# Two cross-attention layers on one core: inverse deviations by exp(-ln(v)/2) and a Newton step, the eighth score pair right behind the seventh, the first attention rounded ahead of the weights

## The chip, the cores and the metric

The kernel runs on one core of a Trainium2 chip. The metric is the device time of one execution in microseconds. A core has a matrix engine (TensorE, PE in the profile; PEld are its weight loads), a vector engine (VectorE, DVE), an engine for activation functions (ScalarE, ACT), a general engine (GpSimd, POOL) and one that issues transfers (SyncE, SP). Each runs its own list of instructions in order; between them stand semaphores.

## The reference

A batch of 4 sequences of 1024 tokens, 256 wide, passes two cross-attention blocks over a context of 64 tokens, 16 heads of 16 each. Both layer norms are computed with the deviation of each token.

```python
# block 0
query, key, value = heads(x @ Wq.T + bq), heads(ctx @ Wk.T + bk), heads(ctx @ Wv.T + bv)
attn = softmax(where(mask, -inf, query @ key.T * scale))
x = x + merge(attn @ value) @ Wo.T + bo
x = (x - mu) / sqrt(var + 1e-5) * gamma + beta
# block 1
Q, K, V = heads(x @ Wq.T + bq), heads(ctx @ Wk.T + bk), heads(ctx @ Wv.T + bv)
sim = softmax(where(causal, Q @ K.T / 4, -1e9))
a = layer_norm(merge(sim @ V) + x)          # (x - mu) * rsqrt(var + 1e-5) * g + b
out = gelu(a @ W1.T + b1) @ W2.T + b2 + a
```

## The kernel before

The 4096 tokens are cut into 8 tiles of 512. Everything lies transposed: 256 features are two chunks of 128 partitions, tokens run along the free dimension, so a tile of a layer's state is 128 x 1024 (two chunks of 512). Products that must be precise are made from a high part (rounded to the matrix engine's format, `_hi`, by ScalarE or GpSimd) and a low part (`_lo`, the rest, by VectorE or GpSimd): hi x hi, hi x lo, lo x hi, three multiplications in a row (L464 to L466, L457 to L459).

The work is a pipeline over tiles with four stages. A step holds up to four tiles at once, named in every engine's `step`: `tx` in attention of block 0, `ty` in attention of block 1, `tv` in the first half of the feed-forward part (w1, gelu), `to` in its second half (w2, output); `tn` is the tile that is loaded next. The first three steps are written out, four more are two rounds of a loop of two steps, then the last full step and three draining ones are written out again. In the first step only `tx` is there, in the second `tx` and `ty`, from the third on `tv`, from the fourth on `to`. The order on each engine is the order of the code; nothing is planned by a scheduler.

The places that the change touches:

- **Scores and sums of attention** (TensorE, `attention`, `scores_pair`, `values`). The 16 heads are scored in eight pairs, `psS` taking two pairs in turn (L610, then the mask by L614 or L616). ScalarE takes the exponential of each (L943, `probs`). After pairs 0 to 3 come the weighted sums and the sums of `probs` of the first half into `psP` (`values(l, t, 0)`, L626 and L629, which stand in the code behind pair 5), and behind pair 7 those of the second half into `psF`. In steps with `ty` and `tv`, half products of block 1's queries (`q1_half`) are put between the pairs (`woven`).
- **Reciprocals** (ScalarE, L957 and L959, `reciprocals`). The sums of `probs` are inverted as exp(-ln(sum)), and VectorE refines the result in a Newton step and multiplies it into the attention (`normalise`, L1161 to L1165).
- **The deviation** (ScalarE `deviation` L963, VectorE `inverse_deviation` L1174 and `normal` L1178). TensorE brings the variance into a half of `psF` (L700), ScalarE takes the square root of variance plus epsilon into `sd` (for block 0 the tile is named `sqsum`, for block 1 `zsum`), VectorE takes the reciprocal and multiplies it into the centred state: `n`. ScalarE rounds `n` to `n_hi` (L971, `normal_hi`), VectorE makes `n_lo` (L1183), and TensorE multiplies both with the next weights. `psF` is also where the transposes of the maxima (`turn_max`, L596) and the second half's sums go, so these wait until the variance has been read.
- **Function tables.** ScalarE's functions come in sets, and a set is loaded by `preload_act_table_set`: before, `sqrt_and_others` for the deviation, `natural_log_exp_and_others` for attention, `gelu_and_others` for the feed-forward part.
- **The first step.** ScalarE rounds three weights there (`weights_1`: wq1 L893, w1 L897, w2 L900) and then the attention of the first tile (L1040: `att_hi`, kept in `q_hi`). VectorE makes the low part (L1272: `att_lo`, kept in `q_lo`), TensorE the output projection, then sums for folded biases (`folds`, L493), then the queries of the second tile (`q0`). On VectorE all low parts of the weights and the folded biases stand behind `att_lo`; `q0` waits for them. GpSimd splits the next tile's x meanwhile (`x_hi` L1288, `x_lo` L1295).

## Time and profile before

| | before |
|---|---|
| median of 3 runs (576.84 to 578.3) | 577.39 us |
| the profiled execution: its time, its span | 576.2 us, 574.1 us |
| mean granted TensorE clock | 0.955 |
| TensorE busy (share of the span) | 510.6 us (89%) |
| VectorE busy | 321.9 us (56%) |
| ScalarE busy | 326.3 us (57%) |
| GpSimd busy | 197.4 us (34%) |

The span goes from the first to the last instruction; 2.1 us of the time lie around it. The chain that ended last is put down to TensorE for 39%, to nothing visible for 25%, to GpSimd for 15%, and to each other engine for 8% or less. A full step takes some 59 us: GpSimd's first instruction on the next x starts at 175.19, 233.81, 293.55 and 352.19 us. The first step ends near 75 us, the second near 130, and draining begins near 478.

### The profile page before, as it was taken

To read this page: it belongs to the slowest core of one execution; us is meant where nothing else is said; L and a number is where in the kernel's file an instruction comes from. 1 tells how busy PE (TensorE), PEld (TensorE's weight loads), DVE (VectorE), ACT (ScalarE), POOL (GpSimd) and SP (SyncE) were. 2 spreads that over 40 slices of the span, in tenths; PEclk is the share of its full clock that TensorE was granted. 3 is DMA by queue.
4 is the path that set the end of the run, shared out by engine and by line. 5 is a ranking of instruction groups with operands and counts; after the bars stand their busy time and mean duration, and the time that the engine had idled before them with its cause. 6 is when DMAs were issued, how large, how long until landed. Compare 5 with 4: busy or idle time off the path is not lost.

```text
span 574.1 us, 7015 instructions
## 1 busy us (share of the span) xinstructions
PE 510.6 (89%) x2288; PEld 333.4 (58%) x2288; DVE 321.9 (56%) x395; ACT 326.3 (57%) x479; POOL 197.4 (34%) x161
## 2 busy tenths in 40 slices
PE   2987779686899999999999999999999998868997
PEld 1644644342476657666676567665766584524776
DVE  2522564629771977187827872797369734864320
ACT  1236235272788368835883588448854785326571
POOL 5320200042056214641363337511833162003753
PEclk9999688697999999999999999999999998978999
DMA  9770051506040615051405250423024220140010
GB/s 271 223 178 0 1 114 50 126 1 148 1 111 3 162 39 124 4 148 38 111 2 113 85 115 11 93 92 89 23 55 107 63 51 1 38 110 1 1 38 37
DMA packets 38528, 42.75 MB, mean 74 GB/s; under 512 B 17763, under 2 KB 21349, under 8 KB 38502
## 3 DMA queue, kind: packets, MB, share of 16 engines
q1 hardware_dynamic: 36244, 41.89, 28.6%
q10 hardware_dynamic: 2258, 0.54, 0.4%
q8 instruction: 14, 0.23, 0.2%
q14 instruction: 12, 0.10, 0.1%
HBM read 11.74 MB, written 5.24 MB: 30 GB/s over the span
## 4 chain that ended last, share of the span: by engine, by line
PE 39%; issue 25%; POOL 15%; DVE 8%; ACT 7%; SPq 3%; DMA 3%; ACTq 0%; POOLq 0%; DVEq 0%
POOL h_lo L1357 6%; PE psP L457 3%; PE psS L610 3%; PE psP L459 3%; PE psP L458 3%; PE psA L464 3%; PE psA L465 2%; PE psA L466 2%; PE psS L581 2%; PE psF L626 2%; PE psP L626 2%; PE psF L629 2%; SPq L352 2%; POOL x_lo L1295 2%; POOL zsum L1346 2%
## 5 line engine op out<-in xcount | busy, mean ns | idle before, releaser
L1357 POOL TENSOR_TENSOR h_lo<-h_f,h_hi 128x512 fp32r<-128x512 f32 x64 | 86.8, 1369 | 165.1 <-ACT h_hi L924 164.8
L943 ACT ACTIVATE probs<-psS 128x512 f32<-128x512 f32 x128 | 72.2, 595 | 39.8 <-PE psS L614 16.1
L1153 DVE TENSOR_REDUCE mx<-psS 128x8 f32<-128x512 f32 x128 | 81.8, 681 | 22.7 <-PE psS L581 11.7
L1161 DVE TENSOR_TENSOR rden<-psP,rinv 128x512 f32<-128x512 f32 x16 | 11.1, 692 | 106.8 <-ACT rinv L959 106.8
L581 PE MATMUL psS<-kb_hi,q_hi 128*128 128x512 f32 x128 | 58.2, 488 | 7.2 <-DVE mx L1153 6.0
L610 PE MATMUL psS<-qs,ks 128*128 128x512 f32 x128 | 55.7, 450 | 8.4 <-DMA qs<-nmx 5.0
L457 PE MATMUL psP<-n_hi,w_hi 128*128 128x512 f32 x128 | 52.3, 409 | 1.5 <-DVE n_lo L1183 1.1
L922 ACT ACTIVATE h_f<-psP,b1f 128x512 f32<-128x512 f32 x64 | 43.9, 686 | 13.1 <-PE psP L459 7.9
L459 PE MATMUL psP<-n_hi,w_lo 128*128 128x512 f32 x128 | 50.1, 392 | 0.0
L458 PE MATMUL psP<-n_lo,w_hi 128*128 128x512 f32 x128 | 50.0, 391 | 0.0
L610 PEld LDWEIGHTS psS<-qs,ks 128*128 128x128 f32 x128 | 25.1, 197 | 34.4 <-ACT probs L943 14.7
L581 PEld LDWEIGHTS psS<-kb_hi,q_hi 128*128 128x128 f32 x128 | 24.8, 194 | 30.3 <-DVE mx L1153 20.7
L457 PE MATMUL psP<-h_hi,w_hi 128*128 128x512 f32 x96 | 41.8, 435 | 0.0
L924 ACT CAST h_hi<-h_f 128x512 fp32r<-128x512 f32 x64 | 39.8, 621 | 2.0
L458 PE MATMUL psP<-h_lo,w_hi 128*128 128x512 f32 x96 | 37.7, 393 | 0.0
L459 PE MATMUL psP<-h_hi,w_lo 128*128 128x512 f32 x96 | 37.7, 392 | 0.0
L457 PEld LDWEIGHTS psP<-n_hi,w_hi 128*128 128x128 f32 x128 | 24.1, 188 | 16.2 <-issue 8.2
L1346 POOL TENSOR_TENSOR zsum<-h_f 128x512 f32<-128x512 f32 x7 | 14.9, 2123 | 48.0 <-ACT h_f L987 48.0
L1288 POOL TENSOR_SCALAR x_hi<-x_raw 128x1024 fp32r<-128x1024 f32 x8 | 8.4, 1052 | 65.2 <-PE psA L565 61.3
L1174 DVE RECIPROCAL zsum<-zsum 128x512 f32<-128x512 f32 x8 | 26.7, 3343 | 7.3 <-ACT zsum L963 7.3
L987 ACT ACTIVATE h_f<-att 128x1024 f32<-128x1024 f32 x7 | 7.4, 1060 | 39.7 <-DVE att L1195 39.7
L1161 DVE TENSOR_TENSOR rden<-psF,rinv 128x512 f32<-128x512 f32 x16 | 11.1, 692 | 33.5 <-ACT rinv L959 33.5
(154 smaller groups left out, 1120.7 us busy)
## 6 DMA issues: line engine op xcount, KB each, us to landing
qs<-q_hi SPq DMA_DIRECT2D x128, 128.0 KB, 2.3
qs<-q_lo SPq DMA_DIRECT2D x64, 128.0 KB, 2.3
x_raw<-in_xT SPq DMA_DIRECT2D x8, 512.0 KB, 4.1
outT<-res SPq DMA_DIRECT2D x16, 256.0 KB, 2.1
raw_w<-in_w1T SPq DMA_DIRECT2D x1, 1024.0 KB, 9.5
raw_w<-in_w2T SPq DMA_DIRECT2D x1, 1024.0 KB, 11.0
ks<-kt_hi_scratch SPq DMA_DIRECT2D x32, 32.0 KB, 1.9
raw_wk<-in_wkT SPq DMA_DIRECT2D x2, 256.0 KB, 4.7
```

The lines of the kernel that those rows point to most:

```text
L457: pe.matmul(out, w_hi[k], a_hi[k], start=start and k == 0, stop=False)
L458: pe.matmul(out, w_hi[k], a_lo[k], start=False, stop=False)
L459: last = pe.matmul(out, w_lo[k], a_hi[k], start=False, stop=stop and k == k_n - 1)
L581: last = pe.matmul(psS[:, c, :], q_hi[l][:, c, tok], kb_hi[l][:, c, :], start=True, stop=not masked)
L610: last = pe.matmul(out, ks[l][:, p, :], qs[:, p // PPC, p % PPC, :], start=True, stop=l == 1 and t.half > 0)
L922: act.activation(h_f[:, g % NHF, :], psP[:, g % 2, :], ACT.Gelu, bias=b1f[:, g:g + 1]).then_inc(h_ready, 1)
L924: act.copy(h_hi[:, g, :], h_f[:, g % NHF, :]).then_inc(h_hi_ready, 1)
L943: act.activation(probs[:, p % NPB, :], psS[:, p % 2, :], ACT.Exp, scale=SCALE).then_inc(pr_ready[l], 1)
L1153: dve.tensor_reduce(mx[l][:, i, c * HC:(c + 1) * HC], psS[:, c, :].rearrange("p (h k) -> p h k", k=KEYS), AXX, ALU.max).then_inc(mx_ready[ ...
L1174: dve.reciprocal(sd[l][:], sd[l][:]).then_inc(rstd_ready[l], 1)
L1346: pool.tensor_tensor(zsum[:], src[:, 0, :], src[:, 1, :], ALU.add).then_inc(sqsum_ready[1], 1)
L1357: pool.tensor_tensor(h_lo[:, g, :], h_f[:, g % NHF, :], f(h_hi[:, g, :]), ALU.subtract).then_inc(h_lo_ready, 1)
```

## The change

- **Deviation.** ScalarE writes ln(variance + epsilon), waits for itself, and overwrites it with exp(-0.5 of it), a rough inverse deviation. VectorE replaces the reciprocal by three dependent steps that refine it: (variance + epsilon) times rough, times rough, then (that minus 3) times rough. The result is -2 times the inverse deviation, and `normal` multiplies with -0.5 on the way. The first of the steps reads `psF`, so the transposes of the maxima (block 0) and the second half's sums (block 1) now wait for that step, not for the Sqrt. The steps use the first chunk of `n` as scratch.
- **Tables.** With Sqrt gone, its set is loaded nowhere, and Exp and Ln stay loaded over the step; only the change to gelu and back is left (and one load in the second to last drain step).
- **Pairs.** In woven steps the eighth pair stands right behind the seventh, and both halves of the query product that stood around it follow.
- **`n_hi` of block 1** is rounded on ScalarE ahead of the reciprocals of the first half, not behind the seventh exponential; on VectorE `n_lo` goes ahead of the first half's `normalise`, and the wait for `res` ahead of the inverse deviation.
- **First step.** `weights_1` is split: wq1 is rounded first, then the attention, then w1 and w2.

On TensorE, from the sums of the first half on, in a woven step (the third; the loop's are alike). `qs,ks` is a pair's scores, `n_hi,wq_hi` and the two below it a half of block 1's queries, `psF<-probs` the sums of the second half. Before:

```order
L629 MATMUL psP<-probs,half 32x512 x4
L610 MATMUL psS<-qs,ks 128x512
L614 MATMUL psS<-nm,select 128x512
L464 MATMUL psA<-n_hi,wq_hi 128x512
L465 MATMUL psA<-n_lo,wq_hi 128x512
L466 MATMUL psA<-n_hi,wq_lo 128x512
L610 MATMUL psS<-qs,ks 128x512
L614 MATMUL psS<-nm,select 128x512
L464 MATMUL psA<-n_hi,wq_hi 128x512
L465 MATMUL psA<-n_lo,wq_hi 128x512
L466 MATMUL psA<-n_hi,wq_lo 128x512
L626 MATMUL psF<-probs,vb 32x512 x4
```

and now:

```order
L631 MATMUL psP<-probs,half 32x512 x4
L612 MATMUL psS<-qs,ks 128x512
L616 MATMUL psS<-nm,select 128x512
L612 MATMUL psS<-qs,ks 128x512
L616 MATMUL psS<-nm,select 128x512
L466 MATMUL psA<-n_hi,wq_hi 128x512
L467 MATMUL psA<-n_lo,wq_hi 128x512
L468 MATMUL psA<-n_hi,wq_lo 128x512
L466 MATMUL psA<-n_hi,wq_hi 128x512
L467 MATMUL psA<-n_lo,wq_hi 128x512
L468 MATMUL psA<-n_hi,wq_lo 128x512
L628 MATMUL psF<-probs,vb 32x512 x4
```

The eighth pair has moved ahead of one half product.

On ScalarE in the same step, from the deviation of block 1 (`zsum`) to the queries of block 1. Before:

```order
L963 ACTIVATE zsum<-psF,eps 128x512
L1018 ACT_TABLE_LOAD
L929 ACTIVATE nm<-psF 16x512
L943 ACTIVATE probs<-psS 128x512 x6
L957 ACTIVATE rden<-psP 128x512
L959 ACTIVATE rinv<-rden 128x512
L943 ACTIVATE probs<-psS 128x512
L971 CAST n_hi<-n 128x1024
L943 ACTIVATE probs<-psS 128x512
L909 ACTIVATE q_hi<-psA,bq1f 128x512 x2
```

and now:

```order
L966 ACTIVATE zsum<-psF,eps 128x512
L968 ACTIVATE zsum<-zsum 128x512
L932 ACTIVATE nm<-psF 16x512
L946 ACTIVATE probs<-psS 128x512 x6
L976 CAST n_hi<-n 128x1024
L960 ACTIVATE rden<-psP 128x512
L962 ACTIVATE rinv<-rden 128x512
L946 ACTIVATE probs<-psS 128x512 x2
L912 ACTIVATE q_hi<-psA,bq1f 128x512 x2
```

The load is gone, the deviation is two instructions, and the cast of `n` stands ahead of Ln and Exp of the sums.

On ScalarE in the first step, from the second half's reciprocals to the sum copies. Before:

```order
L957 ACTIVATE rden<-psF 128x512
L959 ACTIVATE rinv<-rden 128x512
L893 ACTIVATE wq_hi<-raw_wq,vec 128x256 x2
L897 ACTIVATE w_hi<-raw_w,vec 128x1024 x2
L900 CAST w_hi<-raw_w 128x2048
L1040 CAST q_hi<-att 128x1024
L1049 ACTIVATE c<-psA,cbo 128x512 x2
```

and now:

```order
L960 ACTIVATE rden<-psF 128x512
L962 ACTIVATE rinv<-rden 128x512
L893 ACTIVATE wq_hi<-raw_wq,vec 128x256 x2
L1042 CAST q_hi<-att 128x1024
L900 ACTIVATE w_hi<-raw_w,vec 128x1024 x2
L903 CAST w_hi<-raw_w 128x2048
L1053 ACTIVATE c<-psA,cbo 128x512 x2
```

The cast of the attention has moved ahead of w1 and w2. The diff, cut to its core:

```diff
@@ turn_max (TensorE) @@
-                    wait(pe, sd_ready[0], ty.count(1, 1))
+                    wait(pe, dev_step[0], ty.count(2, 1))
...
@@ attention (TensorE) @@
                 scores_pair(l, t, 6)
-                if woven:
-                    q1_half(ty, 1, 0, tx)
...
                 scores_pair(l, t, 7)
                 if woven:
-                    q1_half(ty, 1, 1, tx)
+                    q1(ty, 1, tx)
...
-                    wait(pe, sd_ready[1], tv.count(1, 1))
+                    wait(pe, dev_step[1], tv.count(2, 1))
@@ deviation (ScalarE) @@
-                act.activation(sd[l][:], psF[:, l, :], ACT.Sqrt, bias=eps[:]).then_inc(sd_ready[l], 1)
+                act.activation(sd[l][:], psF[:, l, :], ACT.Ln, bias=eps[:]).then_inc(ln_var_ready[l], 1)
+                act.wait_ge(ln_var_ready[l], t.count(1, 1))
+                act.activation(sd[l][:], sd[l][:], ACT.Exp, scale=-0.5).then_inc(sd_ready[l], 1)
@@ step (ScalarE) @@
                     exponential(0, tx, p, tx)
+                    if p == PPC + 1 and tv is not None:
+                        normal_hi(1, tv)
                     if p == PPC + 1:
                         reciprocals(0, tx, 0, tx)
...
-                    if p == PAIRS - 2 and tv is not None:
-                        normal_hi(1, tv)
@@ inverse_deviation, normal (VectorE) @@
+                rough, tmp = sd[l][:], n[l][:, 0, :]
+                if l == 0:
+                    wait(dve, z1_ready, t.count(KC, 0))
+                wait(dve, n_lo_ready[l], t.count(1, 0))
                 wait(dve, sd_ready[l], t.count(1, 1))
-                dve.reciprocal(sd[l][:], sd[l][:]).then_inc(rstd_ready[l], 1)
+                dve.scalar_tensor_tensor(tmp, psF[:, l, :], EPS, rough, ALU.add, ALU.mult).then_inc(dev_step[l], 1)
+                dve.wait_ge(dev_step[l], t.count(2, 1))
+                dve.tensor_tensor(tmp, tmp, rough, ALU.mult).then_inc(dev_step[l], 1)
+                dve.wait_ge(dev_step[l], t.count(2, 2))
+                dve.scalar_tensor_tensor(rough, tmp, 3.0, rough, ALU.subtract, ALU.mult).then_inc(rstd_ready[l], 1)
...
-                dve.tensor_tensor(n[l][:], (c0 if l == 0 else att)[:], sd[l][:].unsqueeze(1).to_broadcast([P, KC, TOK]),
-                                  ALU.mult).then_inc(n_ready[l], 1)
+                dve.scalar_tensor_tensor(n[l][:], (c0 if l == 0 else att)[:], -0.5, sd[l][:].unsqueeze(1).to_broadcast([P, KC, TOK]),
+                                         ALU.mult, ALU.mult).then_inc(n_ready[l], 1)
@@ step (VectorE) @@
+                if tv is not None:
+                    normal_lo(1, tv)
                 normalise(0, tx, (0,))
-                if tv is not None:
-                    normal_lo(1, tv)
```

## Rows read from the trace of the kernel before

**Rows 1.** TensorE's waits, one loop step (239 to 298): total, times, longest.

```profile
PE psF L626 <- ACT probs L943: 1.0, 1, 1.0
PE psS L581 <- DVE mx L1153: 0.3, 1, 0.3
...
PE psF L700 <- POOL zsum L1346: 0.2, 1, 0.2
```

**Rows 2.** Timeline, TensorE, first and second step: start, us, instruction, [idle before, its end].

```profile
39.73 0.50 PE L614 MATMUL psS<-nm,select 128*128 128x512 f32 x1 [2.23 <-ACT nm L929]
...
60.61 0.77 PE L464 MATMUL psA<-q_hi,wo_hi 128*128 128x512 f32 x1 [4.89 <-DVE q_lo L1272]
...
69.85 0.80 PE L464 MATMUL psA<-x_hi,wq_hi 128*128 128x512 f32 x1 [0.26 <-DVE b1f L1120]
...
86.11 0.80 PE L610 MATMUL psS<-qs,ks 128*128 128x512 f32 x1 [2.60 <-DMA qs<-q_lo]
```

**Rows 3.** Timeline, TensorE, in the drain.

```profile
494.46 0.47 PE L464 MATMUL psA<-n_hi,wq_hi 128*128 128x512 f32 x1 [1.58 <-DVE n_lo L1183]
...
548.86 0.47 PE L457 MATMUL psP<-n_hi,w_hi 128*128 128x512 f32 x1 [1.09 <-DVE n_lo L1183]
```

**Rows 4.** Timeline, ScalarE, first step.

```profile
37.80 1.28 ACT L1018 ACT_TABLE_LOAD   x1
39.09 0.59 ACT L929 ACTIVATE nm<-psF 16x512 fp32r<-16x512 f32 x1
...
56.96 1.04 ACT L1040 CAST q_hi<-att 128x1024 fp32r<-128x1024 f32 x1
```

**Rows 5.** Stretches: length, busy PE, PEld, DVE, ACT, POOL; granted clock, DMA, GB/s.

```profile
42.00:45.00 3.00, 3.00 (x9) 1.31 (x12) 0.00 (x0) 2.03 (x4) 0.00 (x0) 0.50 0.00 0
55.60:66.10 10.50, 5.61 (x17) 4.43 (x17) 8.01 (x9) 3.24 (x4) 3.39 (x2) 0.67 0.00 0
261.00:280.00 19.00, 17.83 (x90) 10.90 (x90) 14.54 (x16) 13.28 (x20) 0.00 (x0) 1.00 0.21 59
```

**Rows 6.** Timeline, VectorE, first step.

```profile
58.03 2.43 DVE L1272 TENSOR_TENSOR q_lo<-att,q_hi 128x1024 fp32r<-128x1024 f32 x1 [3.47 <-ACT q_hi L1040]
```

**Rows 7.** Timeline, GpSimd, first step.

```profile
55.91 1.04 POOL L1288 TENSOR_SCALAR x_hi<-x_raw 128x1024 fp32r<-128x1024 f32 x1 [17.33 <-PE psA L565]
57.04 2.34 POOL L1295 TENSOR_TENSOR x_lo<-x_raw,x_hi 128x1024 fp32r<-128x1024 f32 x1
```

**Rows 8.** Timeline, TensorE, a loop step, from the eighth pair on.

```profile
272.47 0.39 PE L610 MATMUL psS<-qs,ks 128*128 128x512 f32 x1
...
273.39 0.39 PE L466 MATMUL psA<-n_hi,wq_lo 128*128 128x512 f32 x1
274.74 1.06 PE L626 MATMUL psF<-probs,vb 128*32 128x512 f32 x8 [0.95 <-ACT probs L943]
```

**Rows 9.** Timeline, ScalarE, the same loop step.

```profile
249.81 0.69 ACT L963 ACTIVATE sqsum<-psF,eps 128x512 f32<-128x512 f32 x1 [1.80 <-PE psF L700]
...
271.41 0.60 ACT L957 ACTIVATE rden<-psP 128x512 f32<-128x512 f32 x1 [1.34 <-PE psP L629]
...
273.06 1.04 ACT L971 CAST n_hi<-n 128x1024 fp32r<-128x1024 f32 x1
273.99 0.60 ACT L943 ACTIVATE probs<-psS 128x512 f32<-128x512 f32 x1
```

**Rows 10.** Timeline, VectorE, the same loop step.

```profile
251.64 3.34 DVE L1174 RECIPROCAL sqsum<-sqsum 128x512 f32<-128x512 f32 x1
...
265.88 3.35 DVE L1174 RECIPROCAL zsum<-zsum 128x512 f32<-128x512 f32 x1
...
269.32 1.23 DVE L1178 TENSOR_TENSOR n<-att,zsum 128x1024 f32<-128x1024 f32 x1
...
272.71 0.69 DVE L1161 TENSOR_TENSOR rden<-psP,rinv 128x512 f32<-128x512 f32 x1 [2.16 <-ACT rinv L959]
273.43 0.69 DVE L1163 SCALAR_TENSOR_TENSOR rden<-rden,rinv 128x512 f32<-128x512 f32 x1
```

More of the change, by code:

```diff
@@ L281, in build @@
         sd_ready = [sem(f"sd{l}_ready") for l in range(2)]
+        ln_var_ready = [sem(f"ln_var{l}_ready") for l in range(2)]
+        dev_step = [sem(f"dev{l}_step") for l in range(2)]
         rstd_ready = [sem(f"rstd{l}_ready") for l in range(2)]
@@ L887, in keys_values_1, with weights_q1 @@
                 act.copy(v2[1][:], psP[:].rearrange("p k (b d) -> p (k b) d", b=2)).then_inc(v2_ready, 1)
-            def weights_1():
+            def weights_q1():
                 act.wait_ge(loaded["wq1"], 16)
@@ L894, in weights_1 @@
                 last.then_inc(wh_ready, 1)
+            def weights_1():
                 act.wait_ge(loaded["w1"], 16)
@@ L975, in step @@
                 if ty is not None:
-                    act.preload_act_table_set("sqrt_and_others")
                     deviation(0, ty)
@@ L988, in step @@
                     else:
-                        act.preload_act_table_set("sqrt_and_others")
+                        act.preload_act_table_set("natural_log_exp_and_others")
                     if tx is None and ty is not None:
@@ L996, in step @@
                     if ty is not None:
-                        act.preload_act_table_set("natural_log_exp_and_others")
                         for p in range(PAIRS):
@@ L1017, in step @@
                     keys_values_1()
-                act.preload_act_table_set("natural_log_exp_and_others")
                 neg_max_0(tx)
@@ L1031, in step @@
                 if first:
-                    weights_1()
+                    weights_q1()
                 if tv is not None:
@@ L1040, in step @@
                         act.copy(att_hi[:], att[:]).then_inc(att_hi_ready, 1)
-                if ty is not None:
+                if first:
+                    weights_1()
+                if tv is not None:
                     act.preload_act_table_set("natural_log_exp_and_others")
@@ L1213, in drain_step @@
                 if tv is not None:
+                    dve.wait_ge(res_ready, to.count(KC, KC))
                     inverse_deviation(1, tv)
-                    dve.wait_ge(res_ready, to.count(KC, KC))
                     normal(1, tv)
@@ L1254, in step @@
                 if tv is not None:
-                    inverse_deviation(1, tv)
                     if to is not None:
                         dve.wait_ge(res_ready, to.count(KC, KC))
+                    inverse_deviation(1, tv)
                     normal(1, tv)
-                normalise(0, tx, (0,))
                 if tv is not None:
                     normal_lo(1, tv)
+                normalise(0, tx, (0,))
                 if ty is not None:
```

## The prediction, as it was made before the run

> **What bounds the kernel now.** The page's engine rows were read first (they stand in the table ahead): TensorE is busy 89% of the span, every other engine under 60%. So the next view is TensorE's waits, asked for one step at a time. In a step of the loop [rows 1] they come to some 2 us of about 59: one wait of 1.0 us for ScalarE's `probs`, then pieces of 0.2 to 0.3 us. The loop is bound by TensorE, and an edit can win there only what those rows hold. The first tile is another matter: its rows [rows 2] show TensorE standing still for 2.23 us for `nm` and for 4.89 us for `q_lo` (there the low part of the rounded attention, `att_lo`), both ends of serial chains. The drain has two waits for `n_lo`, 1.58 and 1.09 us [rows 3]. So I read each edit against the one of these waits that it touches; what it does to busy time elsewhere is worth nothing by itself. The profiled execution took 576.2 us (span 574.1), the median before is 577.39 us. I subtract from the profiled execution and carry the same subtraction to the median.
>
> **Part 1: the table loads.** Two loads leave each step of the loop. Before, one stood ahead of the Sqrt, one behind it. ScalarE is idle around both there, so in the loop they are worth 0. Only one removed load stands on a chain: that of the first tile [rows 4], where `nm` starts at 39.09, right at the load's end (37.80 + 1.28), and TensorE waits 2.23 us for `nm` [rows 2]. Nothing but the load stands between the value copy and `nm`, so with a gap of 0.01 to 0.02 us `nm` moves forward 1.29 us and TensorE's wait shrinks to 0.94. Gain **1.29 us**, between 0 (if something unseen holds `nm`) and 1.3.
> The Trainium skill (ScalarE: Activation LUTs, What ACT_TABLE_LOAD costs) prices every switch of sets at about 2.66 us, load and drain together. The rows show 1.28 us and the next instruction 0.01 us behind it, so the trace does not agree; by the page's figure, as an estimate, this removal would be worth 2.66 us instead of 1.29.
> A second effect is TensorE's clock. Behind that wait of 2.23 us the stretch 42 to 45 was granted 0.50, the 1.2 GHz level [rows 5], and behind the waits of 4.89 and 2.60 us multiplications took 0.77 and 0.80 us [rows 2] where the same operations take 0.47 behind a wait of 1.58 [rows 3] and 0.39 behind none [rows 8]. Behind the loop's waits of 0.95 us no such fall follows. The shortened wait is nearest to those, so I expect the 2.4 GHz level here. In 42 to 45 TensorE was busy all 3.00 us, which would be 1.50; ScalarE's four exponentials in it take 2.03 [rows 5] and then set the pace. Gain 3.0 - 2.0 = **1.0 us** (0 to 1.5).
>
> **Part 2: attention rounded ahead of the weights.** In the first tile `att` is complete at 54.56 (58.03 less the 3.47 us that VectorE stood idle [rows 6]), but ScalarE rounds it only at 56.96 [rows 4], behind w1 and w2. Now it is first: 54.6 to 55.65. VectorE's subtraction can start at 55.68. It took 2.43 us at 58.03, where a tensor_tensor of the same size takes 1.23 [rows 10]: GpSimd's `x_lo` ran from 57.04 to 59.38 [rows 7], and the VectorE instruction ended 1.08 us behind that. So these two exclude each other. At 55.68 VectorE comes 0.23 us ahead of GpSimd's `x_hi` (55.91), takes 1.23 us and ends at 56.91; with the 0.15 us from there to TensorE seen at 60.61, the output projection starts at 57.06 in place of 60.61: 3.55 us earlier.
> What is late next: `q0` of the second tile (69.85 [rows 2]) waits for the bias sums, which wait for all low weight parts on VectorE, and for `x_lo` on GpSimd. In 55.6 to 66.1 VectorE holds 8.01 us of work, 1.20 of it the stall, and GpSimd 3.39 [rows 5]. If all of it excludes each other it ends at 55.68 + 6.81 + 3.39 = 65.88, and with the 0.26 us behind the folds `q0` starts near 66.2. By TensorE's own work as it ran, from 60.61 to 69.85 without another wait, `q0` starts at 57.06 + 9.24 = 66.30. Both say **3.6 us**. Ends: 0 if GpSimd takes both its turns first (then 58.03 stays), 2.5 if only `x_hi` does (1.04 us), 5.8 if the projection runs at 2.4 GHz (its half of the 9.24 us takes 2.5 less) and nothing excludes anything. The weights' high parts end at 59.6 on ScalarE, one cast of 1.04 us and a shift later than 56.96; the first to need them is VectorE's low part, counted here. The sum copies that queue behind them on ScalarE start near 60, when the projection has only just ended or still runs.
>
> **Part 3: eighth pair behind the seventh, and `n_hi` ahead of the reciprocals.** This is the 0.95 us wait [rows 8]. It comes six times: in the step before the loop, the four of the loop and the one behind it. TensorE has multiplied all it has at 273.78 [rows 8] and waits for the eighth exponential, which ends at 274.59 [rows 9], because ScalarE put the 1.04 us cast of `n_hi` ahead of it (273.06), and because the eighth pair was scored only at 272.47. Now the pair is scored at 271.8, and the cast moves into ScalarE's 1.34 us of idleness ahead of Ln at 271.41, if `n` is there. ScalarE then runs Ln, Exp, and two exponentials from 272.58 to 273.66. TensorE's order is only permuted: the same 6 multiplications now follow the eighth pair and end at about 273.7. So the wait goes: **0.95 us** a step. The half sums behind (`values`, reciprocals, w1) all shift by the same, since ScalarE waits for TensorE there. It is between 0.4 (one semaphore step per instruction more than I count) and 0.95.
> Is `n` there? VectorE's reciprocal started at 265.88 and `n` at 269.32, 3.44 us [rows 10]. Three steps replace it: dependent VectorE operations of this size start 0.72 us apart [rows 10], so 2.17 us, and the bigger `n` spans 268.1 to 269.35. ScalarE is free for the cast at 270.07. Slack 0.7 us; and Ln is delayed only if `n` comes after 270.25.
>
> **Part 4: the deviation itself.** ScalarE's Sqrt (0.69 us, 0.72 to what follows it [rows 9]) becomes Ln and Exp. The Ln and Exp of the reciprocals take 1.30 us from Ln's start to VectorE's first step on their result (271.41 [rows 9] to 272.71 [rows 10]); with Ln as long as the Sqrt, since both read PSUM with a bias, 1.38. That is +0.66 us on the chain. VectorE gives back 3.39 - 2.17 = 1.22. The chain shortens by **0.56 us**, VectorE's queue by 1.2. Ends: -0.3 (each new operation 0.29 us dearer) to 0.9. Where does that land? In the loop the first layer's reciprocal started at 251.64 because VectorE was busy until then; the Sqrt had begun at 249.81, so the Exp would be done at 251.2 and still not be waited for. So the maxima come 1.1 us earlier: of the small waits [rows 1] the 0.2 us for `zsum` goes in five steps, the 0.3 us for `mx` in two. That is 5 x 0.19 + 2 x 0.31 = **1.6 us**. In the step before the loop the scores are in the way after 0.2 us. In the drain two chains var, deviation, `n`, `n_lo` end in TensorE's waits of 1.58 and 1.09 us [rows 3]: 2 x 0.56 = **1.1 us**. In the second tile the transposes of the maxima now also wait for the first new VectorE step, 0.7 us; TensorE waits 2.60 us for a DMA right behind [rows 2], which covers it; uncovered it would cost that 0.7 once. In the loop's steps it is done long before the transposes.
>
> **Sum.** 1.29 + 1.0 + 3.6 + 6 x 0.95 + 0.2 + 1.6 + 1.1 = 14.5 us. The profiled execution becomes 561.7, the median 577.39 - 14.5 = **562.9 us**.
>
> **Rivals.**
> (a) *The eighth exponential is still last.* Against it: 273.66 against 273.7, so nearly a tie, and a tie is where small delays show. If half of the wait stays, 6 x 0.5 = 3.0 us are missing: 565.9.
> (b) *The clock and GpSimd take the first tile's gain back*: 1.2 GHz stays at 42 to 45, and `x_hi` gets in ahead of the subtraction. 1.0 + 1.1 us missing: 565.0. For it: 0.23 us between two engines decides.
> (c) *More than counted*: `q0` of the second tile at 2.4 GHz (its 12 multiplications stood 0.43 us apart, in the loop 0.23): 2.4 us more, 560.5. Against it: `q0` follows the folds again, as it did when it ran low.
> (d) *Slower*: the new two-input VectorE steps stand still while GpSimd runs, as the subtraction at 58.03 did, so `n` is late, the cast stands in ScalarE's queue with `n` not ready, and Ln, both exponentials and TensorE's `values` wait behind it. It costs from `n` at 270.25 on, one for one, six times; the sum turns against the change from 0.9 + 14.5/6 = 3.3 us of lateness on, which asks 1.8 us of each of the three steps; at 3.9 us it gives 562.9 + 6 x 3.0 = 580.9. Against it: GpSimd has no busy time at all in 261 to 280 [rows 5].
> The Trainium skill (SBUF — State Buffer, SBUF: two separate sides) says the port pair that VectorE and GpSimd share is locked for a whole instruction, and that VectorE takes it with two SBUF inputs; the reciprocal has one input, two of the new steps have two. It speaks against the change in the way of (d); the empty GpSimd row leaves it nothing to collide with in the loop.
> (e) *The first tile does not get what it says*: something not in the rows (a late weight, a DMA) holds `nm` and `q0` where they are. 1.29 + 1.0 + 3.6 us missing, 568.8. Against it: both waits name an instruction of ScalarE or VectorE as the last, and no DMA.
>
> **How the numbers follow.** Forecast 562.9 with its small errors 0.52; (a) 0.16; (b) 0.13; (c) 0.11; (e) 0.06; (d) 0.02. A measurement here tells 0.3%, 1.7 us, from no change. Faster by more: 0.96 (all but (d) and two hundredths); same 0.02; slower 0.02. The range reaches past (c) below, to 559.3 (562.9 - 2.4 - 1.2, the upper ends of the clock term, 0.5, and of the two drain chains, 0.7), and above to 567.5, between (a) and (b) alone and both at once (562.9 + 3.0 + 2.1 = 568.0).
>
> **What would show it.** Right: TensorE's wait `psF` for `probs` gone from the steps in the loop; `q_lo` wait in the first tile near 1.3 us and `nm` wait near 0.95; three VectorE steps of about 0.7 us where the reciprocal was; four table loads a pair of steps fewer; the drain's `n_lo` waits 0.55 shorter. Wrong: a wait at `values` still above 0.3 us (a), an output projection that starts more than 2 us behind the end of the rounding (b), or ScalarE idle in front of the `n_hi` cast (d).

## The result, and the profile after

| | before | after |
|---|---|---|
| median, range (4 runs each, side by side) | 577.24 us (576.84 to 578.3) | 558.2 us (557.57 to 559.69) |
| ratio, 95% interval | | 0.9675 (0.965 to 0.97) |
| profiled execution: time, span | 576.2, 574.1 us | 557.57, 555.4 us |

Faster, as forecast, but by 19 us in place of 14.5: the time lies 4.7 us below the forecast and 1.1 us below the low end of the range. In a second measurement of the same kernel (experiment 9) it took 558.31 us, ratio 0.9672 (0.9648 to 0.9697).

The page of the kernel after, engines, granted clock and chain:

```profile
PE 502.4 (90%) x2288; PEld 333.4 (60%) x2288; DVE 305.5 (55%) x427; ACT 313.0 (56%) x477; POOL 201.5 (36%) x161
...
PEclk9999689697999999999999999999999999978999
...
PE 77%; DVE 8%; ACT 5%; SPq 3%; DMA 3%; issue 2%; POOL 1%; ACTq 0%; DVEq 0%
```

TensorE's share hardly moved (89% before, 90% after); that is no measure of the gain. TensorE in the first and second step, answering to [rows 2]:

```profile
39.34 0.50 PE L616 MATMUL psS<-nm,select 128*128 128x512 f32 x1 [0.81 <-ACT nm L932]
...
55.45 0.47 PE L466 MATMUL psA<-q_hi,wo_hi 128*128 128x512 f32 x1 [1.32 <-DVE q_lo L1286]
...
64.84 0.80 PE L466 MATMUL psA<-x_hi,wq_hi 128*128 128x512 f32 x1 [1.73 <-DVE b1f L1124]
...
78.49 0.60 PE L598 MATMUL psF<-ident,mx 128*16 128x128 f32 x4 [1.48 <-DVE n L1183]
81.16 0.79 PE L612 MATMUL psS<-qs,ks 128*128 128x512 f32 x1 [2.07 <-DMA qs<-q_lo]
```

2.23 became 0.81, 4.89 became 1.32. A new wait of 1.73 us for the folded biases (`b1f`) stands where 0.26 stood. The transposes wait 1.48 us for the first new VectorE step, and the DMA wait behind them covers it. ScalarE in the first step ([rows 4]): no load between the value copy and `nm`, and the attention rounded at 52.99:

```profile
37.80 1.01 ACT L887 COPY v<-psP 128x1024 f32<-128x1024 f32 x1 [7.57 <-PE psP L489]
38.71 0.58 ACT L932 ACTIVATE nm<-psF 16x512 fp32r<-16x512 f32 x1
...
52.99 1.05 ACT L1042 CAST q_hi<-att 128x1024 fp32r<-128x1024 f32 x1 [1.41 <-DVE att L1169]
```

VectorE ([rows 6]) and GpSimd ([rows 7]) behind it, after:

```profile
54.08 1.23 DVE L1286 TENSOR_TENSOR q_lo<-att,q_hi 128x1024 fp32r<-128x1024 f32 x1 [1.12 <-ACT q_hi L1042]
...
55.42 3.61 DVE L1131 SCALAR_TENSOR_TENSOR wq_lo<-raw_wq,vec,wq_hi 128x256 fp32r<-128x256 f32 x2
...
64.63 0.15 DVE L1124 TENSOR_TENSOR b1f<-psS,vec 128x8 f32<-128x8 f32 x1
```

```profile
54.31 1.90 POOL L1302 TENSOR_SCALAR x_hi<-x_raw 128x1024 fp32r<-128x1024 f32 x1 [14.70 <-PE psA L567]
56.30 2.46 POOL L1309 TENSOR_TENSOR x_lo<-x_raw,x_hi 128x1024 fp32r<-128x1024 f32 x1
```

The subtraction got in 0.23 us ahead of `x_hi` and took its plain 1.23 us; `x_hi` was held (1.90 against 1.04), and then VectorE's `wq_lo` was held by `x_lo` (3.61; it ended 0.27 us behind `x_lo`).

A loop step. TensorE's waits from 240 to 298, answering to [rows 1], are two; the one of 1.0 us is gone:

```profile
PE psF L700 <- DVE att L1169: 0.3, 1, 0.3
PE psF L598 <- DVE mx L1157: 0.2, 1, 0.2
```

TensorE at the second half's sums, answering to [rows 8], multiplies without a listed gap (0.40 us from the last query product to the sums, 0.33 in the first attention of the second step before, 95.25 to 95.58, where nothing is waited for):

```profile
264.12 0.40 PE L468 MATMUL psA<-n_hi,wq_lo 128*128 128x512 f32 x1
264.52 1.06 PE L628 MATMUL psF<-probs,vb 128*32 128x512 f32 x8
```

VectorE in place of the first reciprocal of [rows 10]: three steps 0.72 us apart, and the maxima 2.05 us behind the first of them. Before, the maxima stood 3.26 us behind the start of the reciprocal (251.64):

```profile
254.90 1.22 DVE L1153 TENSOR_REDUCE mx<-psS 128x8 f32<-128x512 f32 x2
```

```profile
243.50 0.68 DVE L1183 SCALAR_TENSOR_TENSOR n<-psF,sqsum 128x512 f32<-128x512 f32 x1
244.21 0.69 DVE L1185 TENSOR_TENSOR n<-n,sqsum 128x512 f32<-128x512 f32 x1
244.94 0.69 DVE L1187 SCALAR_TENSOR_TENSOR sqsum<-n,sqsum 128x512 f32<-128x512 f32 x1
245.55 1.28 DVE L1157 TENSOR_REDUCE mx<-psS 128x8 f32<-128x512 f32 x2
```

The drain, answering to [rows 3]:

```profile
476.40 0.47 PE L466 MATMUL psA<-n_hi,wq_hi 128*128 128x512 f32 x1 [1.16 <-DVE n_lo L1197]
...
530.21 0.47 PE L459 MATMUL psP<-n_hi,w_hi 128*128 128x512 f32 x1 [0.57 <-DVE n_lo L1197]
```

**Where the time went.** The two profiled executions, cut at the same instructions of TensorE and ScalarE (us). "First sums" are a step's first multiplication of L700.

| stretch | before | after | gain | predicted |
|---|---|---|---|---|
| start to value copy | 36.77 | 37.80 | -1.03 | 0 |
| value copy to `nm` | 2.32 | 0.91 | 1.41 | 1.29 |
| `nm` to first half's `values` | 5.25 | 4.39 | 0.86 | 1.0 |
| to second half's `values` | 4.72 | 4.36 | 0.36 | 0 |
| to the output projection | 11.55 | 7.99 | 3.56 | 3.55 |
| to `q0` | 9.24 | 9.39 | -0.15 | 0.05 |
| to the third step's first sums | 60.72 | 60.67 | 0.05 | 0 |
| third step | 58.57 | 57.42 | 1.15 | 1.15 |
| the loop's four steps | 236.86 | 228.75 | 8.11 | 5.18 |
| last full step | 59.39 | 56.09 | 3.30 | 1.14 |
| drain | 85.10 | 84.06 | 1.04 | 1.1 |
| sum | | | 18.66 | 14.5 |

Not every row belongs to the change. The value copy starts between 36.47 and 39.32 us in the thirteen profiled executions, though no edit touches what comes ahead of it, so the 1.03 us in the first row are of these two executions. The 0.36 us up to the second half are too: experiments 2 and 3, which leave that part as it was, took 4.36 us there. The third step is taken up below.

The surplus stands in two rows, the loop and the last full step. The wait of 0.95 us accounts for what it should: 0.95 in each. The rest of a loop step's gain lies at its head, in what I call the score stretch: from the step's second sums to its third, in which block 0's scores, VectorE's maxima and the feed-forward products alternate. Each group of scores uses `psS` again and so waits for the maxima of the group before it, and on VectorE the inverse deviation stands ahead of the first maxima. It shrank from 9.13 to 7.98 us in one kind of step and from about 8.79 to 7.79 in the other (the loop is two steps long), together 4.31 us in the loop and 0.90 in the last full step: **5.2 us, where I had put 1.6**. The remaining 1.44 us of the last full step lie at its end (7.09 us from the second half's `values` to the next first sums before, 5.65 after).

Why the listed waits told so little is seen in one group of scores in the score stretch. TensorE before (the second sums, one group, the third sums):

```profile
251.83 1.12 PE L700 MATMUL psF<-zsum,ones 128*128 128x512 f32 x2
...
254.87 0.39 PE L459 MATMUL psP<-h_hi,w_lo 128*128 128x512 f32 x1
255.57 0.50 PE L581 MATMUL psS<-kb_hi,q_hi 128*128 128x512 f32 x1 [0.31 <-DVE mx L1153]
255.91 0.40 PE L583 MATMUL psS<-tile_id,nm 128*128 128x512 f32 x1
256.17 0.50 PE L581 MATMUL psS<-kb_hi,q_hi 128*128 128x512 f32 x1
256.51 0.39 PE L583 MATMUL psS<-tile_id,nm 128*128 128x512 f32 x1
256.74 0.39 PE L457 MATMUL psP<-h_hi,w_hi 128*128 128x512 f32 x1
...
260.96 1.12 PE L700 MATMUL psF<-zsum,ones 128*128 128x512 f32 x2 [0.19 <-POOL zsum L1346]
```

and the same group after:

```profile
243.70 1.13 PE L700 MATMUL psF<-zsum,ones 128*128 128x512 f32 x2
...
246.74 0.39 PE L461 MATMUL psP<-h_hi,w_lo 128*128 128x512 f32 x1
246.96 0.39 PE L583 MATMUL psS<-kb_hi,q_hi 128*128 128x512 f32 x1
...
247.89 0.40 PE L459 MATMUL psP<-h_hi,w_hi 128*128 128x512 f32 x1
...
251.36 0.39 PE L461 MATMUL psP<-h_hi,w_lo 128*128 128x512 f32 x1
251.68 1.12 PE L700 MATMUL psF<-zsum,ones 128*128 128x512 f32 x2
```

A multiplication is shown 0.39 us long, but in a full stream the next one starts 0.23 us later (254.42, 254.65 and 254.87 before; after, the starts from 244.89 to 251.36 are 0.22 to 0.24 us apart throughout). An idle time is counted from the end of the shown 0.39. So the wait listed as 0.31 is a start 0.70 us behind the last in place of about 0.23, and the starts inside the group are 0.34, 0.26, 0.34 and 0.23 apart. From the product ahead of the group to the one behind it it is 1.87 us before and 1.15 after: 0.72 us lost under a label of 0.31. The next group lost 0.17 us (257.90 to 259.24, after 249.04 to 250.21) with no label at all, and the third sums, listed as 0.19, lost 0.25 (they start 0.57 us behind the product ahead of them, 0.32 after). That makes 1.14 of the 1.15 us, where the list showed 0.50.

### The profile page after: what moved, and what is told of

Its sections match the earlier page's. It is cut to its first block, busy times and chain, and to the rows that moved or that the text cites. A ratio compares the mean times of both kernels' runs of the same rounds, so it can differ in the third digit from the quotient of the medians.

```text
span 555.4 us, 7049 instructions
## 1 busy us (share of the span) xinstructions
PE 502.4 (90%) x2288; PEld 333.4 (60%) x2288; DVE 305.5 (55%) x427; ACT 313.0 (56%) x477; POOL 201.5 (36%) x161
## 4 chain that ended last, share of the span: by engine, by line
PE 77%; DVE 8%; ACT 5%; SPq 3%; DMA 3%; issue 2%; POOL 1%; ACTq 0%; DVEq 0%
PE psP L459 8%; PE psP L461 8%; PE psP L460 8%; PE psS L612 6%; PE psS L583 5%; PE psA L466 4%; PE psA L468 4%; PE psA L467 4%; PE psF L700 4%; PE psF L628 3%; PE psP L628 3%; PE psF L631 3%; PE psS L616 3%; PE psP L631 3%; PE psS L585 2%
## 5 line engine op out<-in xcount | busy, mean ns | idle before, releaser
L583 PE MATMUL psS<-kb_hi,q_hi 128*128 128x512 f32 x128 | 56.3, 473 | 6.0 <-DVE mx L1157 4.9
L1197 DVE TENSOR_TENSOR n_lo<-n,n_hi 128x1024 fp32r<-128x1024 f32 x16 | 19.5, 1221 | 23.4 <-ACT n_hi L976 23.4
L585 PE MATMUL psS<-tile_id,nm 128*128 128x512 f32 x72 | 28.9, 402 | 0.0
```

The source lines that it names most:

```text
L583: last = pe.matmul(psS[:, c, :], q_hi[l][:, c, tok], kb_hi[l][:, c, :], start=True, stop=not masked)
L585: last = pe.matmul(psS[:, c, :], nm[:, tok], tile_id[:], start=False, stop=True)
```

## The experiments

Two theories of the surplus. **V**: VectorE's queue sets the pace of the score stretch, so each microsecond taken out of that queue shortens the stretch by as much, until TensorE's own work is the limit; waits of a few tenths hide most of it. The rivals: **L**, the deviation is worth what the list of waits shows and the rest comes with the new order; **T** in experiment 4, the table loads that are gone give it. In 5 and 6, theory K says that the cast of `n_hi` caused the 0.95 us wait, theory P that the place of the eighth pair did; in 7, T says that TensorE sets the pace after the change. Diffs of 1, 4 to 8 and 10 are against the changed kernel (1 and 5 put old lines back), those of 2 and 3 against the kernel before.

**1. Deviation alone**: pair, casts and rounding back in their old places.

```diff
+                if woven:
+                    q1_half(ty, 1, 0, tx)
...
-                    if p == PPC + 1 and tv is not None:
-                        normal_hi(1, tv)
...
+                normalise(0, tx, (0,))
...
-                    weights_q1()
+                    weights_1()
```

> The kernel before with the deviation and the tables of the changed one alone (ScalarE's order, the pairs and the first step's roundings as before). Theory V: VectorE's queue sets the score stretch at the head of each loop step, so the 1.2 us that it wins there bring 1.0 us a step, which is more than the listed waits of 0.2 to 0.6; with 1.4 us for the first tile's load, 1.2 us for the clock behind it and 0.8 us in the drain the gain is 8.6 us: 568.6 us. Rival L: the loop's extra came with the new order of ScalarE's work and of the pairs; then this kernel gains only the 1.6 us of listed waits there, in all 5.0 us: 572.2 us.

Measured 571.99 us (568.18 to 572.58), ratio 0.9887 (0.9832 to 0.9943). The total came out by L's number, the loop by V's. The score stretch is 7.99 and 7.78 us, just as with the whole change; loop steps are 1.0 and 1.1 us shorter than before; the 0.95 us waits stand. What the total lacks went elsewhere in the profiled execution: its value copy started 2.3 us later than before (39.07 against 36.77), the second step took 57.57 us from its first sums to the third step's, against 55.44 before, and the third 59.93 against 58.57. One stretch of that second step:

```profile
114.00:119.00 5.00, 5.00 (x19) 4.07 (x18) 0.00 (x0) 2.06 (x4) 2.36 (x1) 0.68 0.02 3
```

Granted clock 0.68, while in the corresponding stretches before (115 to 120) and after (110 to 115) it is 1.00 and 33 multiplications fit in place of 19. A late start and a lower granted clock outside the loop took back more than the first tile had gained; the total alone would have pointed to the wrong theory.

**2. The order alone** (pair, `n_hi` cast and `n_lo`, with Sqrt and reciprocal).

```diff
-                if woven:
-                    q1_half(ty, 1, 0, tx)
...
+                    if p == PPC + 1 and tv is not None:
+                        normal_hi(1, tv)
```

> The kernel before with the eighth pair behind the seventh, the cast of block 1's n ahead of the reciprocals and VectorE's n_lo ahead of normalise; Sqrt, reciprocal and loads stay. Theory V: n is ready at 270.5 instead of 269.4, so Ln starts some 0.2 us late and 0.75 of the 0.95 us wait goes in six steps: 4.5 us, 572.7 us; the score stretch of a loop step stays at 8.5 us. Rival L: the score stretch shrinks to 7.5 us here, with 5 us more: 567.7 us.

Measured 570.71 us (569.65 to 572.41), 0.9897 (0.9851 to 0.9943). The wait at `psF` is gone from all six steps, loop steps are 0.91 and 0.84 us shorter, and the score stretch is 9.14 and 8.81 as before, as V had put it. The total is 2 us under V's number: the output projection came 0.88 us earlier (GpSimd's `x_hi` began only at 59.17 there, and `q_lo` took 1.54 us in place of 2.43), and the end of the last full step took 5.65 us (1.44 us less). Deviation 1.0 and order 0.9 us a step make the 1.95 of the whole change: in the loop the two parts add.

**3. The rounding alone.**

```diff
-                    weights_1()
+                    weights_q1()
...
+                if first:
+                    weights_1()
```

> The kernel before with the first tile's attention rounded ahead of w1 and w2. Both theories: the output projection starts 3.5 us earlier, the second tile's queries 3.4 us earlier because the low weight parts and GpSimd's x_lo fill the time up to there: 573.8 us. If nothing held these queries but the projection at 2.4 GHz, 5.8 us: 571.4 us.

Measured 574.78 us (573.76 to 578.2), 0.9966 (0.9939 to 0.9993). The second half's `values` to the projection took 7.98 us (11.55 before), so the 3.6 us are there. The profiled execution started 2.55 us later than the one before (value copy at 39.32), and it lost 1.4 us between the first sums of the third step and GpSimd's first instruction on the next x (45.96 us against 44.59 before), behind a wait of 4.1 us, and 0.7 us in the second tile's queries and the second step (9.56 and 55.83 us against 9.24 and 55.44).

**4. The new tables, the reciprocal kept**: ScalarE takes the deviation by Ln and Exp(+ln/2), VectorE the reciprocal.

```diff
-                act.activation(sd[l][:], sd[l][:], ACT.Exp, scale=-0.5).then_inc(sd_ready[l], 1)
+                act.activation(sd[l][:], sd[l][:], ACT.Exp, scale=0.5).then_inc(sd_ready[l], 1)
...
+                dve.reciprocal(sd[l][:], sd[l][:]).then_inc(rstd_ready[l], 1)
```

> The changed kernel with Exp(+0.5 ln) and VectorE's reciprocal of it, so that tables, loads and all orders are the changed kernel's, and only VectorE's 2.2 us are 3.4 us again. Theory V: the score stretch of a loop step goes back from 7.4 to 8.5 us (5 us in all), some 0.2 us of the wait for the eighth exponential come back in six steps (1 us), each drain chain is 1.2 us longer (2 us): 566 us. Rival T: the removed loads and ScalarE's free time made the loop shorter; then only the drain loses, 560.5 us.

Measured 569.89 us (568.78 to 571.19), 0.9881 (0.9836 to 0.9925). No loads stand in the loop, and yet the stretch is back at 9.14 and 8.86 us. So theory T falls: the removed loads are worth nothing in the loop. VectorE in that kernel:

```profile
248.51 3.34 DVE L1178 RECIPROCAL sqsum<-sqsum 128x512 f32<-128x512 f32 x1
251.77 1.22 DVE L1157 TENSOR_REDUCE mx<-psS 128x8 f32<-128x512 f32 x2
```

3.26 us to the maxima in place of 2.05, and a step 1.1 to 1.2 us longer. The total is 3.9 us above V's number. In the profiled executions that excess lies ahead of the loop: the third step took 59.88 us against 57.42 with the change, the second 57.26 against 55.39 (with 1.1 us won just ahead of it), and the value copy started 0.7 us later. The drain's waits became 2.26 and 1.75, and behind the first of them 487 to 493 was granted 0.72 (see experiment 10), but as a whole the drain grew by 1.7 us, less than the 2 that V had counted.

**5. The `n_hi` cast put back** (and with it VectorE's `n_lo` behind the first half's `normalise`), the pair left where the change put it.

```diff
-                    if p == PPC + 1 and tv is not None:
-                        normal_hi(1, tv)
...
+                    if p == PAIRS - 2 and tv is not None:
+                        normal_hi(1, tv)
```

> The changed kernel with ScalarE's cast of n_hi (and VectorE's n_lo) put back to their old places behind Ln and Exp of the first reciprocals; the eighth pair stays right behind the seventh. Theory K (it is the cast's 1.04 us in ScalarE's queue that the wait of 0.95 us came from): the wait at psF's values comes back at 0.7 to 1.0 us in six steps, 558.2 + 6 x 0.9 = 563.6. Rival P (moving the pair was enough): no wait above 0.2 us there, 558.2 to 559.

Measured 563.65 us (562.97 to 564.43), 0.9781 (0.9751 to 0.9811), as theory K had put it. The wait is back, in all six steps:

```profile
266.62 0.40 PE L468 MATMUL psA<-n_hi,wq_lo 128*128 128x512 f32 x1
267.97 1.07 PE L628 MATMUL psF<-probs,vb 128*32 128x512 f32 x8 [0.95 <-ACT probs L946]
```

**6. The pair put back**, the cast left early.

```diff
+                if woven:
+                    q1_half(ty, 1, 0, tx)
...
-                    q1(ty, 1, tx)
+                    q1_half(ty, 1, 1, tx)
```

> The changed kernel with the eighth pair of scores back between the two halves of the query products; the cast of n_hi stays early. Theory K (the cast was what held the eighth exponential): in the kernel before, the eighth score was complete near 273.1 and ScalarE took the exponential at 273.99 only because of the cast, so without the cast the exponential ends near 273.7, when TensorE has done the rest: at most 0.1 us a step is lost, 558.2 to 558.9. Rival P (the pair's place decides as well): a wait of 0.4 us or more at psF's values, 561 or more.

Measured 559.82 us (559.48 to 560.12), 0.9708 (0.968 to 0.9737). Steps are 0.05 to 0.1 us longer than with the change, and no wait is listed there. So of Part 3 the cast is nearly all. The total is 1.6 us above the changed kernel, of which six such steps explain some 0.4; the cause of the rest stays open.

**7. No Newton step.**

```diff
-                dve.scalar_tensor_tensor(tmp, psF[:, l, :], EPS, rough, ALU.add, ALU.mult).then_inc(dev_step[l], 1)
...
-                dve.scalar_tensor_tensor(rough, tmp, 3.0, rough, ALU.subtract, ALU.mult).then_inc(rstd_ready[l], 1)
...
+                dve.tensor_tensor(n[l][:], (c0 if l == 0 else att)[:], sd[l][:].unsqueeze(1).to_broadcast([P, KC, TOK]),
+                                  ALU.mult).then_inc(n_ready[l], 1)
```

> The changed kernel without the Newton step (the refinement of the deviation is left out): n is c0 times exp(-ln(v)/2), one VectorE instruction instead of four, 2.1 us less in VectorE's queue and on the chain from the variance to n. Theory T (with the change TensorE sets the loop's step): the score stretch, 7.98 and 7.79 us, shrinks by 0.2 at most; only the drain's two waits for n_lo (1.16 and 0.57) go, 558.2 - 1.7 = 556.5, 555.5 with what the loop gives. Rival V (VectorE's queue still sets the score stretch): it shrinks by another 0.5 to 1.1 us a step, 551 to 554.

Measured 555.38 us (554.46 to 559.26), 0.9646 (0.9596 to 0.9697). The stretch is 7.90 and 7.79 us: 2.1 us less on VectorE give 0.1 there at most, and 0.1 to 0.25 in a whole step. With the change TensorE sets the pace there: without the three steps VectorE is early and waits for TensorE's scores before its first maxima.

```profile
246.45 1.29 DVE L1157 TENSOR_REDUCE mx<-psS 128x8 f32<-128x512 f32 x2 [1.74 <-PE psS L585]
```

Both `n_lo` waits of the drain are gone.

**8. Folded biases ahead of w2's low part**, for the new 1.73 us wait.

```diff
-                dve.wait_ge(wh_ready, W_ORDER["w2"])
-                dve.tensor_tensor(w2_lo[:], raw_w2[:], f(w2_hi[:]), ALU.subtract).then_inc(wl_ready, 1)
...
                     folded_biases(1)
+                    dve.wait_ge(wh_ready, W_ORDER["w2"])
+                    dve.tensor_tensor(w2_lo[:], raw_w2[:], f(w2_hi[:]), ALU.subtract).then_inc(wl_ready, 1)
```

> The changed kernel with VectorE's low part of w2 moved behind the sums that give the folded biases, for which the second tile's first query product waits 1.73 us at 64.84. If that wait is all that holds it: the product starts 1.0 to 1.7 us earlier, 557.0 to 556.5, and up to 2.4 us more if TensorE then keeps its 2.4 GHz level there (554). Rival (the folds end a serial chain, and GpSimd, not the low part of w2, holds the sums): no more than 0.3 us, 558.

Measured 558.05 us (555.66 to 558.41), 0.9666 (0.963 to 0.9701): no gain that shows. The place itself did what it should:

```profile
63.72 0.80 PE L466 MATMUL psA<-x_hi,wq_hi 128*128 128x512 f32 x1 [0.26 <-DVE b1f L1124]
```

`q0` starts 7.42 us behind the projection in place of 9.39. Against the profiled execution of the changed kernel the gain is lost by the fourth step: the value copy starts 0.85 us later, the second step takes 55.93 against 55.39 us, and the third, from its third sums to the next first sums, 46.92 against 45.51. But the changed kernel's own second profile (experiment 9) took 56.02 and 46.81 there, so it is that one execution that ran well, not this one that ran badly. Against that second profile the 2.0 us stand, behind a start 1.07 us later.

**9. The changed kernel again, and both edits together** (7 and 8).

> The changed kernel once more, unchanged, beside the next one on the same chip. Loop steps of 56.7 and 57.65 us again, since nothing in them varied from run to run; the stretch from the first statistic to x_hi in the third step (43.4 to 46.0 in the runs so far) and the end of step 7 (5.65 to 7.3) may come out otherwise. 558.2, within 557.5 to 560.

> Both edits that looked like gains together: no Newton step (the refinement of the deviation is left out), and the folded biases ahead of the low part of w2. If the two add: 555.4 - 0.2 = 555.2 by the medians of the two runs, 553.3 if the 2.0 us that the second tile's query product gained are kept this time and not lost again to a lower granted clock in the second and third step.

Measured 558.31 us (556.71 to 558.99) and 553.24 (552.44 to 553.85), ratio to before 0.9672 (0.9648 to 0.9697) and 0.9588 (0.9564 to 0.9611). Together the two edits give 5.1 us over the changed kernel, where experiment 7 alone had given 2.8, so here the 2 us of experiment 8 show. This is the fastest version; without the refinement its deviation is only as exact as ScalarE's Ln and Exp. Loop steps of the changed kernel were 56.7 and 57.6 us again. Its third step was not the same: 58.72 us against 57.42. First the execution of the result, then this one, the same 4 us of the step:

```profile
136.00:140.00 4.00, 2.05 (x6) 1.05 (x6) 2.39 (x5) 2.36 (x3) 1.37 (x1) 1.00 0.00 0
```

```profile
136.40:140.40 4.00, 2.60 (x5) 1.45 (x6) 1.41 (x3) 1.77 (x3) 1.34 (x1) 0.71 0.00 0
```

One kernel, granted 1.00 in one execution and 0.71 in the other.

**10. One VectorE step more**: the first of the three done twice.

```diff
                 dve.scalar_tensor_tensor(tmp, psF[:, l, :], EPS, rough, ALU.add, ALU.mult).then_inc(dev_step[l], 1)
+                dve.wait_ge(dev_step[l], t.count(3, 1))
+                dve.scalar_tensor_tensor(tmp, psF[:, l, :], EPS, rough, ALU.add, ALU.mult).then_inc(dev_step[l], 1)
```

> The changed kernel with the first of the three VectorE steps done twice, so 0.72 us more in VectorE's queue and in the chain from the variance to n. Theory V (the score stretch follows VectorE's queue one for one, and the change ended just where TensorE takes over): the stretch grows from 7.98 and 7.79 to 8.5 to 8.7 and 8.3 to 8.5, steps of 57.3 and 58.3 us, the drain's n_lo waits 0.72 longer; 558.2 + 5 x 0.62 + 1.4 = 562.7. Rival L (only waits that are listed count, and after the change none of those for the maxima is left in the loop): the stretch stays within 0.2 us, 558.2 + 1.4 = 559.6 to 560.5.

Measured 568.35 us (566.36 to 568.94), 0.9843 (0.981 to 0.9877). The stretch is 8.71 and 8.43 us, 0.73 and 0.64 longer for 0.72 us of VectorE, as V had put it. TensorE's listed waits in such a step, 246 to 304:

```profile
PE psF L598 <- DVE mx L1157: 0.3, 1, 0.3
PE psF L700 <- DVE att L1169: 0.3, 1, 0.3
PE psF L700 <- POOL zsum L1362: 0.2, 1, 0.2
```

Against the changed kernel's list that is 0.3 us more, and no score multiplication is in it, while the step is 0.75 us longer. The total rose by 10 us where I had expected 4.5. Of the surplus in the profiled execution, against the profile of experiment 9, 1.6 us lie in the drain, where it took 10.06 us from the second sums to the third (7.76 there), 1.6 more than the 0.72 added. The value copy started 0.85 us later, the third step took 0.85 us more, and the second 57.63 against 56.02, with 0.9 us won just ahead of it; the rest is spread. Behind the `n_lo` wait, now 1.86 us, TensorE ran low:

```profile
484.90:490.90 6.00, 5.94 (x17) 4.19 (x18) 1.88 (x3) 1.85 (x3) 1.22 (x1) 0.72 0.00 0
```

The same place is granted 1.00 behind 1.16 us (after) and behind 1.58 us (before).

The dose curve, with VectorE's time from its first step on the deviation to the maxima behind it, and the score stretch of the two kinds of loop step:

| kernel | VectorE, us | score stretch, us |
|---|---|---|
| no Newton step (7) | 0 | 7.90, 7.79 |
| the change; deviation alone (1) | 2.05 | 7.98, 7.79 |
| one step more (10) | 2.77 | 8.71, 8.43 |
| reciprocal, new tables (4) | 3.26 | 9.14, 8.86 |
| before; order alone (2) | 3.26 | 9.13, 8.80 |

Flat to 0.1 us up to the change, nearly one for one beyond it.

## Why the prediction was wrong, point by point

- **The failed step** is the one of Part 4 that read the maxima's gain off the list of waits: "of the small waits [rows 1] the 0.2 us for `zsum` goes in five steps, the 0.3 us for `mx` in two. That is 5 x 0.19 + 2 x 0.31 = **1.6 us**." Its mechanism held (the maxima come 1.2 us earlier), its size did not: 5.2 us. Experiments 4 and 10 show that the stretch follows VectorE's queue nearly one for one, 1 and 2 that the deviation alone shortens it and the new order does not, and 7 that the change ends where TensorE takes over. The same mistake stands ahead of it, as "an edit can win there only what those rows hold": they held some 2 us a step, of which the change touched 1.0 plus 0.2 to 0.5, and it won 1.95 to 2.1.
- **Table load of the first tile**: 1.41 us from the copy to `nm` against 1.29. The Trainium skill (ScalarE: Activation LUTs, What ACT_TABLE_LOAD costs) prices a switch at about 2.66 us, some 1283 ns of it the load itself and some 1380 ns a drain. The load agrees with the 1.28 us of [rows 4], which the prediction did not say; the whole does not agree with the 1.41 us that the removal brought. The loop's loads were worth 0, as put (experiment 4).
- **Clock there**: 0.86 us against 1.0; the stretch 41 to 44 after was granted 1.00 where 42 to 45 had 0.50 [rows 5]. Another 0.36 us up to the second half did not come from the change, as said under the table.
- **Attention first**: the projection 3.56 us earlier against 3.55. `q0` gained 3.4 against 3.6, by the first of the two ways that I gave. The projection ran at 2.4 GHz (granted 1.00 from 55.4 to 58.2), as the upper end of Part 2 had allowed, but the bias sums on VectorE came no earlier, and a wait of 1.73 us took it back; experiment 8 moved them and `q0` came 2.0 us earlier. `q0` itself stayed low (granted 0.50 from 64.8 to 70), so rival (c) did not come.
- **Eighth pair and cast**: the 0.95 us wait went from all six steps, as put. I named both moves; the cast does it nearly alone (5 and 6). The near tie of rival (a) cost 0.07 us a step (0.40 us to the sums in place of 0.33).
- **Drain**: the waits fell by 0.42 and 0.52, sum 0.94, against 1.1. The second tile's new wait for the first VectorE step was covered, as put.
- **Third step**: 1.15 us against 1.15, but that is luck. In the second profile of the changed kernel (experiment 9) the same step took 58.72 us, 0.15 more than before; the 0.95 us wait was gone there too, and 4 us of the step were granted 0.71 in place of 1.00. In experiment 3, which leaves that step as it was, it took 59.95.
- **Not in the sum**: 1.44 us at the end of the last full step. Its 8.1 us were granted 0.79 before and the corresponding 6.5 us after 1.00:

```profile
477.70:485.80 8.10, 6.90 (x29) 3.25 (x30) 4.38 (x7) 4.00 (x6) 2.77 (x3) 0.79 0.00 0
```

```profile
461.50:468.00 6.50, 5.14 (x29) 2.85 (x30) 4.22 (x7) 2.74 (x5) 2.79 (x3) 1.00 0.01 3
```

  behind nearly the same wait (1.63 and 1.62 us). Of the profiled executions, this end took 7.09, 7.29 and 6.71 us in the three kernels that have both the pair and the cast in their old places (before, 1, 3; granted 0.75 to 0.79) and 5.65 us in the ten others. The 0.95 us wait alone does not do it: experiment 5 has it in all its steps and took 5.65. Why the two moves together do that was not settled; it may be an effect of the order, or of single executions.
- **Rivals**: (d) did not come: VectorE's new steps took 0.68 to 0.69 us each in the loop. Nor did (b) and (e): the first tile gave what it was to give.

## What to carry to other kernels

In a profile like this one a list of waits is a lower bound: multiplications are shown 0.39 us long and start 0.23 us apart, so a stall of up to 0.16 us is not listed at all, and a longer one is listed short. Where two engines hand work back and forth in small pieces, measure the whole stretch between two fixed instructions, and compare it with TensorE's starts in a full stream; here VectorE's queue was worth nearly its full length down to that floor. And compare stretches, not totals, when single edits are put on trial: here the totals of experiments 1, 4 and 10 lay 3 to 6 us from what theory V had put, for a later start and for other steps that ran longer, in part at a lower granted clock, while the stretch that they were made for decided between the theories to a tenth.

## What the runs showed of the hardware that was not expected

- The same program gets a different granted clock at the same place in different executions (0.71 and 1.00 in the third step, experiment 9), behind waits of 4.1 us; that step took 58.72 and 57.42 us. Differences of this size hide gains of 1 to 2 us in a total (experiments 3 and 8).
- Time won at one place went with time lost at the next. In the four profiled executions in which the second tile's queries took 4.2 to 4.4 us from `q0` to the first sums (1, 4, 7, 10), the second step took 57.2 to 57.6 us; in the nine others they took 4.9 to 5.3 and the second step 55.4 to 56.1. In experiment 1, 109 to 114 of that step was granted 0.50 and 114 to 119 0.68.
- In the drain, TensorE kept its 2.4 GHz level behind waits of 1.16 and 1.58 us and fell behind one of 1.86 (0.72 over 6 us), so a chain that is 0.72 us longer cost 2.3. The length of the wait does not decide alone: behind waits of 1.87 us in the first draining step, 500 to 506 was granted 0.72 after the change and 512.5 to 518.5 1.00 in experiment 4.
- VectorE and GpSimd held each other up in both directions in the first step: `x_hi` 1.90 us against 1.04, `wq_lo`, two small instructions, 3.61 us against 0.86 before (its next, `w_lo`, took 2.47 in both). That agrees with the Trainium skill (SBUF — State Buffer, SBUF: two separate sides) on a shared port that is held for a whole instruction: `wq_lo` ended only after `x_lo` had.
